# Expert rows kept as two planes, by lower and higher expert number, and added in two passes

## The chip, the cores and the metric

The kernel runs on one core of a Trainium2 chip. The metric is the time of one execution on the device in microseconds (us), as the median of several runs. The core's engines work side by side and meet only at semaphores: TensorE (PE in the profile; its weight loads are PEld), VectorE (DVE), ScalarE (ACT), GpSimd (POOL) and SyncE (SP), which mostly issues DMAs.

## The reference

One graph layer and one mixture-of-experts layer over N = 3125 nodes of D = 256 features, all float32:

```python
x = x + gnn(layernorm(x), W, edges)      # normalised adjacency times x @ W.T, 53125 edges with loops
t = layernorm(x)
probs = softmax(t @ router_w.T)          # 8 experts
rw, re = top_k(probs, 2)
rw = rw / max(rw.sum(-1), 1e-12)         # combine[n, re[n]] = rw[n], else 0
out = t
for e in range(8):
    h = gelu(t @ w1[e] + b1[e], exact)
    out = out + combine[:, e:e+1] * (h @ w2[e] + b2[e])
x = x + out
```

So each node gets two expert rows, each scaled by its own weight, on top of `x + t`. What matters for the change is the last line: for each node two rows of 256 numbers, computed by two different experts, are to be brought back to the node and added.

## The kernel before

The nodes lie in 25 tiles of 128 (`NT`, `P`); `X` holds them all, node 128t + p in partition p. After the graph layer comes the expert layer, in three steps.

Routing goes in five chunks of five tiles (`NB`, `BT`). `pick` (VectorE) finds the first and second expert of each node by probability, writes the two weights to `cw[:, t, 0:2]` and, behind each node's row in `rows16`, a note of two numbers: the number of the node's first row in the return buffer, and the first expert. POOL then writes each row with its note twice into the DRAM tensor `dispatched_rows`, into the regions of both experts (L684). When all counts are known, VectorE makes the list of tiles: 128 rows of one expert at a time, experts in order, MT = 56 tiles in all, the surplus ones at the end empty. `tab` holds per tile the expert number `ej`, `tiles` and `ends` per expert the number of tiles and its running sum.

The expert loop takes the 56 tiles in order. SP loads a tile's rows transposed (`load_rows`, L543; it waits for the tile eight back to be done) and half of the notes (`load_notes`, L465). TensorE multiplies with the first weights (L1501), ScalarE applies the activation (L845, L850), VectorE makes the second half-precision part (L1269), TensorE multiplies with the second weights (L1513), VectorE scales the result into one of YR = 6 buffers of `ysb` (`scale_rows`, L1278), and POOL sends its 128 rows with an indirect DMA to `expert_rows` in DRAM (L693). Where each row goes comes from the note (`read_notes`, once every eight tiles): row 2n + k of the buffer for node n, with k = 0 if the tile's expert is the node's first expert and 1 if not. `s_ret[u]` counts the returns of the buffer u, 16 for each. In the first 25 tiles POOL also forms `x + t` in `X` (`s_xup`).

The end: after its last row load SP waits for all returns and for TensorE, loads `expert_rows` in five DMAs of five tiles with both rows of each node side by side (2 KB in one piece), and then writes each chunk of five tiles out when it is finished. VectorE, behind its last `scale_rows`, waits for a chunk and adds, tile by tile, the first row and then the second; the second add of a tile waits for the first (`link` makes VectorE wait for the instruction it wraps). `s_fin` counts tiles that are finished. SP's part and VectorE's part:

```python
for u in range(YR):
    sp.wait_ge(s_ret[u], 16 * len(range(u, MT, YR)))
sp.wait_ge(s_y, MT)
...
    sp.dma_start(yplanes[...], planes[:, c * BT:(c + 1) * BT, :, :]).then_inc(s_planes[c], 16)

    link(dve.scalar_tensor_tensor(X[:, t, :], yplanes[:, t, 0, :], cw[:, t, 0:1], X[:, t, :], ALU.mult, ALU.add))
    dve.scalar_tensor_tensor(X[:, t, :], yplanes[:, t, 1, :], cw[:, t, 1:2], X[:, t, :], ...).then_inc(s_fin, 1)
```

Each engine runs its instructions in the order in which they stand in its block; there is no planner.

Of the kernel before, what the change touches and what calls it, by code (L numbers as in the profile page):

```python
# [15 lines left out]
F32 = mybir.dt.float32  # L16
# [7 lines left out]
P = 128  # L24


def gnn_moe(nc, x, src, dst, W, router_w, w1, b1, w2, b2, out):
# [40 lines left out]
    with ctx:  # L68
# [53 lines left out]
        RB = 3  # L122
        YR = 6
        HB = 3
# [3 lines left out]
        MT = (2 * N - NE) // P + NE  # L128
        assert MT % GT == 0 and MT // GT <= 7
        NGR = MT // GT  # L130
# [9 lines left out]
        xn2 = half(2 * BT * D * 2).bitcast(F32).rearrange("p (t d) -> p t d", d=D)  # L140
        yplanes = arena[:, 0:2 * NT * 2 * D].bitcast(F32).rearrange("p (t k d) -> p t k d", k=2, d=D)
        xts = half(XR * 2 * D).rearrange("p (u c n) -> p u c n", u=XR, n=P)
# [3 lines left out]
        ysb = half(YR * 2 * D).bitcast(F32).rearrange("p (u d) -> p u d", d=D)  # L146
        MOE = 2 * max(taken[0], 2 * NT * 2 * D)

# [45 lines left out]
        late = lay(second, 0, SECOND)  # L194
        wf = second[:, 0:2 * NE * 2 * KD * D].bitcast(F32).rearrange("p (e o w) -> p e o w", e=NE, o=2)
        wpass = arena[:, 0:2 * NE * 2 * KD * D].bitcast(F32).rearrange("p (e o w) -> p e o w", e=NE, o=2)
        assert NE * 2 * KD * D * 4 <= SECOND
# [41 lines left out]
        posI = moe(P, [NT, 2], I32)  # L239
        cw = moe(P, [NT, 2], F32)  # L240
        xgain = moe(P, [NT], F32)
        xshift = moe(P, [NT], F32)
# [144 lines left out]
        s_idx2 = sem("return_rows_known")  # L387
        s_planes = [sem(f"expert_rows_loaded_{c}") for c in range(NB)]
        s_fin = sem("outputs_ready")
# [78 lines left out]
        def _(sp):  # L468
# [76 lines left out]
            for g in range(NGR):  # L545
# [5 lines left out]
                for u in range(GT // 2, GT):  # L551
                    load_rows(g * GT + u, at[u])

            for u in range(YR):
                sp.wait_ge(s_ret[u], 16 * len(range(u, MT, YR)))
            sp.wait_ge(s_y, MT)
            planes = ybuf.rearrange("(t p k) d -> p t k d", p=P, k=2)
            for c in range(NB):
                sp.dma_start(yplanes[:, c * BT:(c + 1) * BT, :, :], planes[:, c * BT:(c + 1) * BT, :, :]).then_inc(s_planes[c], 16)
            for c in range(NB):  # L560
# [300 lines left out]
        def _(dve):  # L861
# [257 lines left out]
            def pick(c):  # L1119
                note = rows16[:, c % RB, :, 2 * D:ROW].bitcast(F32)  # L1120
                dve.wait_ge(s_exd, c + 1)
                if c >= RB:
                    dve.wait_ge(s_disp[c % RB], 16 * 2 * BT * (c // RB))
                link(dve.tensor_reduce(m12[:, 0, :], probs[:], AXX, ALU.add))
                link(dve.reciprocal(m12[:, 1, :], m12[:, 0, :]))
                link(dve.tensor_tensor(probs[:], probs[:], wide8(m12[:, 1, :]), ALU.mult))
                link(dve.tensor_reduce(m12[:, 0, :], probs[:], AXX, ALU.max))
                link(dve.tensor_tensor(eq[:], probs[:], wide8(m12[:, 0, :]), ALU.is_equal))
                link(dve.tensor_tensor(eq[:], eq[:], rev8[:], ALU.mult))
                link(dve.tensor_reduce(m12[:, 2, :], eq[:], AXX, ALU.max))  # L1130
                link(dve.tensor_tensor(hot1[:], rev8[:], wide8(m12[:, 2, :]), ALU.is_equal))
                dve.tensor_scalar(note[:, :, 1], m12[:, 2, :], -1.0, float(NE), ALU.mult, ALU.add)
                link(dve.scalar_tensor_tensor(picked[:], hot1[:], -4.0, probs[:], ALU.mult, ALU.add))
                link(dve.tensor_reduce(m12[:, 1, :], picked[:], AXX, ALU.max))
                link(dve.tensor_tensor(eq[:], picked[:], wide8(m12[:, 1, :]), ALU.is_equal))
                link(dve.tensor_tensor(eq[:], eq[:], rev8[:], ALU.mult))
                link(dve.tensor_reduce(m12[:, 2, :], eq[:], AXX, ALU.max))
                link(dve.tensor_tensor(hot2[:], rev8[:], wide8(m12[:, 2, :]), ALU.is_equal))
                link(dve.tensor_tensor(picked[:], hot1[:], hot2[:], ALU.add))
                if c == NB - 1:  # L1140
                    link(dve.tensor_scalar(picked[:, BT - 1, :], picked[:, BT - 1, :], live[:], None, ALU.mult))
                dve.tensor_copy(hots16[:], picked[:]).then_inc(s_hs, 1)
                link(dve.tensor_tensor(m12[:, 2, :], m12[:, 0, :], m12[:, 1, :], ALU.add))
                link(dve.tensor_scalar(m12[:, 2, :], m12[:, 2, :], 1e-12, None, ALU.max))
                link(dve.reciprocal(m12[:, 3, :], m12[:, 2, :]))
                dve.tensor_tensor(cw[:, c * BT:(c + 1) * BT, 0], m12[:, 0, :], m12[:, 3, :], ALU.mult)
                dve.tensor_tensor(cw[:, c * BT:(c + 1) * BT, 1], m12[:, 1, :], m12[:, 3, :], ALU.mult)
                dve.tensor_copy(note[:, :, 0].bitcast(I32), tok2[:, c * BT:(c + 1) * BT])
                link(dve.tensor_reduce(counts[:, 0, :], picked[:].rearrange("p q e -> p e q"), AXX, ALU.add))
                link(dve.tensor_tensor(carry[:], carry[:], counts[:, 0, :], ALU.add))  # L1150
                dve.tensor_copy(carry16[:, (c + 1) % 2, :], carry[:]).then_inc(s_hs, 1)
# [82 lines left out]
            link(dve.tensor_scalar(first, first, float(NE * REG), None, ALU.min))  # L1234
            dve.tensor_copy(rowI[:], first[0:1, :]).then_inc(s_list, 1)

            dve.wait_ge(s_list, 1)
# [21 lines left out]
            def read_notes(g):  # L1259
                at = slice(g * GT, (g + 1) * GT)  # L1260
                dve.wait_ge(s_inf[g], 16 * GT)
                link(dve.tensor_tensor(samef[:, at], infos[:, at, 1], ej[:, at], ALU.is_equal))
                link(dve.tensor_scalar(otherI[:, at], samef[:, at], -1.0, 1.0, ALU.mult, ALU.add))
# [8 lines left out]
            def scale_rows(j):  # L1272
# [3 lines left out]
                if j % GT == 0:  # L1276
# [3 lines left out]
                                         ALU.mult, ALU.add).then_inc(s_yd, 1)  # L1280

            chosen = [None]
            dve.wait_ge(s_b2, 16)
            for j in range(MT + LAG):
                if j < MT:
                    second_hidden(j)
                    if j % GT == 0:
                        read_notes(j // GT)
                if j >= LAG:
                    scale_rows(j - LAG)  # L1290

            for c in range(NB):
                dve.wait_ge(s_planes[c], 16)
                for q in range(BT):
                    t = c * BT + q
                    dve.wait_ge(s_xup, t + 1)
                    link(dve.scalar_tensor_tensor(X[:, t, :], yplanes[:, t, 0, :], cw[:, t, 0:1], X[:, t, :],  # L1297
                                                  ALU.mult, ALU.add))
                    dve.scalar_tensor_tensor(X[:, t, :], yplanes[:, t, 1, :], cw[:, t, 1:2], X[:, t, :],  # L1299
                                             ALU.mult, ALU.add).then_inc(s_fin, 1)  # L1300
# [244 lines left out]
```

## Time and profile before

| | us |
|---|---|
| median of 3 runs (lowest to highest) | 550.87 (550.61 to 552.05) |
| the profiled execution | 551.94 |
| its span, from the first to the last instruction | 550.2 |
| busy in it: PE, DVE, ACT, POOL | 391.2, 396.2, 268.1, 175.3 |

The profile is of one execution. All times in it count from the start of its span. A busy share is an average over stages that have different limits; a change to one stage is to be read in that stage, from its timeline and from the waits in front of its instructions. Rows of the timeline give the start, the length, the engine (SPq is the queue of DMAs that SP issues), the line of the kernel, the operation with its tiles and shapes, how many instructions are merged in the row, and in brackets the idle time before it with what ended that.

### The profile page before, as it was taken

To read this page: it belongs to the slowest core of one execution; us is meant where nothing else is said; L and a number is where in the kernel's file an instruction comes from. 1 tells how busy PE (TensorE), PEld (TensorE's weight loads), DVE (VectorE), ACT (ScalarE), POOL (GpSimd) and SP (SyncE) were. 2 spreads that over 40 slices of the span, in tenths; PEclk is the share of its full clock that TensorE was granted. 3 is DMA by queue.
4 is the path that set the end of the run, shared out by engine and by line. 5 is a ranking of instruction groups with operands and counts; after the bars stand their busy time and mean duration, and the time that the engine had idled before them with its cause. 6 is when DMAs were issued, how large, how long until landed. Compare 5 with 4: busy or idle time off the path is not lost.

```text
span 550.2 us, 12531 instructions
## 1 busy us (share of the span) xinstructions
PE 391.2 (71%) x3866; PEld 328.6 (60%) x3866; DVE 396.2 (72%) x901; ACT 268.1 (49%) x684; POOL 175.3 (32%) x213
## 2 busy tenths in 40 slices
PE   2255899557799999999999698500059999999100
PEld 1153787345699999999988498400047677777100
DVE  3999966699788888888657758799523555555196
ACT  0798069447455555555500297540046667776000
POOL 4146036550000000000000106777706887655300
PEclk9999579855699999999999755555578999999755
DMA  6911000038677575756792202225235887865396
GB/s 202 376 59 31 1 2 0 8 84 180 120 122 122 122 120 120 122 121 122 120 272 95 72 27 79 106 98 180 90 60 122 137 136 152 144 143 109 128 390 210
DMA packets 145863, 67.46 MB, mean 123 GB/s; under 512 B 122682, under 2 KB 138752, under 8 KB 145676
## 3 DMA queue, kind: packets, MB, share of 16 engines
q1 hardware_dynamic: 136012, 52.53, 41.2%
q0 software_dynamic: 5760, 14.14, 8.3%
q10 hardware_dynamic: 4032, 0.03, 0.6%
q8 instruction: 34, 0.56, 0.4%
q14 instruction: 25, 0.20, 0.1%
HBM read 21.18 MB, written 18.76 MB: 73 GB/s over the span
## 4 chain that ended last, share of the span: by engine, by line
PE 56%; DVE 14%; issue 9%; POOL 7%; DMA 6%; SPq 4%; ACT 2%; POOLq 0%; DVEq 0%; ACTq 0%
PE bank L1388 25%; PE bank L1501 7%; PE bank L1513 7%; POOL dispatched_rows L684 7%; PE bank L1406 5%; PE bank L1374 4%; DMA arena<-arena 3%; SPq L543 3%; PE bank L1342 3%; DVE X L1297 2%; DVE X L1299 2%; DVE second L923 2%; PE bank L1364 1%; DMA arena<-expert_rows 1%; ACT arena L763 1%
## 5 line engine op out<-in xcount | busy, mean ns | idle before, releaser
L1388 PE MATMUL bank<-arena 128*128 128x256 f16 x1250 | 150.2, 274 | 2.2 <-DMA arena<-arena 2.2
L763 ACT ACTIVATE arena<-bank 128x400 f16<-128x400 f32 x200 | 88.2, 507 | 82.9 <-PE bank L1406 75.8
L1388 PEld LDWEIGHTS bank<-arena 128*128 128x128 f16 x1250 | 118.8, 98 | 15.6 <-issue 2.4
L1501 PE MATMUL bank<-arena 128*128 128x128 f16 x672 | 61.7, 229 | 36.1 <-DMA arena<-dispatched_rows 33.4
L1072 DVE SCALAR_TENSOR_TENSOR X<-bank,rsdown,X 128x256 f32<-128x256 f32 x125 | 58.0, 479 | 31.8 <-PE bank L1388 31.8
L1501 PEld LDWEIGHTS bank<-arena 128*128 x672 | 49.2, 100 | 48.6 <-issue 38.8
L693 POOL DMA_INDIRECT expert_rows<-arena x56 | 56.9, 1016 | 44.9 <-DVE arena L1278 34.8
L1406 PE MATMUL bank<-second,arena 128*128 128x100 f16 x800 | 59.1, 227 | 15.4 <-DVE second L1063 11.9
L1269 DVE SCALAR_TENSOR_TENSOR arena<-arena 128x256 f16<-128x256 f32 x56 | 27.8, 498 | 55.4 <-ACT arena L850 53.5
L1406 PEld LDWEIGHTS bank<-second,arena 128*128 128x128 f16 x800 | 51.2, 108 | 20.7 <-ACT arena L763 9.6
L684 POOL DMA_INDIRECT dispatched_rows<-arena x50 | 51.0, 1020 | 34.8 <-DVE arena L1116 20.1
L1063 DVE TENSOR_TENSOR arena<-iotah,second 128x2048 f16<-128x2048 f16 x50 | 60.8, 1216 | 1.5 <-PE bank L1406 1.4
L646 POOL MEMSET done<- 1x1 f32 x1 | 0.1, 88 | 191.1 <-DVE X L1072 191.1
L845 ACT ACTIVATE arena<-bank,arena 128x128 f32<-128x128 f32 x112 | 45.1, 453 | 29.4 <-PE bank L1501 25.4
L1513 PE MATMUL bank<-arena 128*128 x336 | 48.4, 279 | 3.6 <-DVE arena L1269 3.0
L1063 DVE TENSOR_TENSOR second<-keytab,second 128x1600 f16<-128x1600 f16 x50 | 49.2, 983 | 0.0
L1513 PEld LDWEIGHTS bank<-arena 128*128 128x128 f16 x336 | 28.1, 98 | 15.7 <-issue 5.6
L1342 PE MATMUL bank<-second 128*64 128x50 f16 x416 | 25.1, 223 | 11.1 <-DVE second L923 10.4
L1342 PEld LDWEIGHTS bank<-second 128*64 128x64 f16 x416 | 22.5, 149 | 13.9 <-DVE second L923 13.5
L850 ACT ACTIVATE arena<-arena 128x256 f16<-128x256 f32 x56 | 28.4, 508 | 1.8
L923 DVE TENSOR_TENSOR second<-iotah,second 128x1024 f16<-128x1024 f16 (+1 forms) x52 | 28.7, 618 | 0.5 <-PE bank L1342 0.5
L635 POOL TENSOR_TENSOR X<-X,second 128x256 f32 x25 | 18.1, 725 | 32.5 <-ACT second L755 32.2
(276 smaller groups left out, 530.9 us busy)
## 6 DMA issues: line engine op xcount, KB each, us to landing
arena<-expert_rows SPq DMA_DIRECT2D x5, 1280.0 KB, 12.3
arena<-in_L_ffn_w SPq DMA_DIRECT2D x16, 256.0 KB, 5.9
second<-in_L_ffn_w SPq DMA_DIRECT2D x16, 256.0 KB, 3.8
X<-in_x SPq DMA_DIRECT2D x4, 768.0 KB
out<-X SPq DMA_DIRECT2D x4, 640.0 KB
dispatched_rows<-arena SPq DMA_DIRECT2D x9, 130.0 KB
arena<-in_L_ffn_b SPq DMA_DIRECT2D x1, 1024.0 KB, 5.6
arena<-dispatched_rows SPq DMA_TRANSPOSE x56
```

What stands on the lines that cost most here:

```text
L684: pool.indirect_dma_start(xs, bass.IndirectOffsetOnAxis(posI[:, t, w:w + 1], 0), rows16[:, c % RB, q, :].bitcast(I32), None, bounds_check= ...
L693: pool.indirect_dma_start(ybuf, bass.IndirectOffsetOnAxis(idxI[:, j:j + 1], 0), ysb[:, j % YR, :], None, bounds_check=2 * NP - 1, oob_is_e ...
L763: act.activation(CNT[:, t % 2, :].rearrange("p (a d) -> p a d", a=NT)[:, :, g * SD:(g + 1) * SD], bank[g % CB][:, 0:NT * SD].rearrange("p ...
L845: act.activation(hidf[:, j % 2, f * P:(f + 1) * P], bank[j % HB][:, f * P:(f + 1) * P], ACT.Gelu, bias=b1t[:, f, j:j + 1], scale=tab[:, 0, ...
L923: last = dve.tensor_tensor(hot[:, b % DR, :, :].rearrange("p w (c b) -> p w c b", b=2), iotah[:, 0:c].rearrange("p (c b) -> p c b", b=2).u ...
L1063: last = dve.tensor_tensor(hot[:, s, :, :].rearrange("p w (c b) -> p w c b", b=2), table.rearrange("p (c b) -> p c b", b=2).unsqueeze(1).t ...
L1072: dve.scalar_tensor_tensor(X[:, a, :], half_slot(n), rsdown[:, a:a + 1], X[:, a, :], ALU.mult, ALU.add).then_inc(s_aa, 1)
L1342: last = mm(bank[7][0:DL, 0:DH], srclows[:, b % DR, c, :], srchighs[:, b % DR, c, :], start=False, stop=False)
L1388: last = mm(half_slot(n), AT[:, d % (2 * BT), c * BT + q, :], H[:, s, d, :], start=(j == 0 and s == 0), stop=(j == BT - 1 and s == 1))
L1406: last = mm(bank[g % CB][:, 0:NT * SD].rearrange("p (a d) -> p a d", a=NT)[:, :, w * GROUP:(w + 1) * GROUP], hotlow[:, g // SPS, g % SPS * ...
L1501: last = mm(bank[j % HB][:, f * P:(f + 1) * P], wparts[:, bass.ds(expert[j], 1), 0, sw, k * D + f * P:k * D + (f + 1) * P].rearrange("p e ...
L1513: last = mm(bank[3 + j % 4][:, 0:D], hid[:, j % HB, sh, k * P:(k + 1) * P], wparts[:, bass.ds(expert[j], 1), 1, sw, k * D:(k + 1) * D].rea ...
```

## The change

The row's place in the return buffer no longer goes by first and second choice but by expert number: k = 0 for the node's lower expert, 1 for the higher. `pick` keeps both expert numbers of every node (as `revs`, 8 minus the number) and notes their larger value, the lower expert's. `read_notes` compares it with the tile's own (`ejrev`). `order_weights`, eight small VectorE operations on 128 x 25 numbers behind tile 4, sorts the two weights into `cwlow` and `cwhigh`.

No lower expert can be expert 7. VectorE therefore counts, per buffer, the tiles that lie before `ends` of the seventh expert (`early_tiles`, `returnsI`); SP loads the seven counts into registers, waits for so many returns, and loads the lower rows into `ylow` (where the weights were before they were split). After all returns it loads the higher rows into `yhigh`. Each load takes 1 KB of every 2 KB in DRAM. VectorE adds all lower rows, waits for the last of those once, and adds the higher rows. `ysb` has seven buffers instead of six, so that 56 tiles fill each one eight times.

The diff without the declarations of the small tiles and semaphores:

```diff
-        YR = 6
+        YR = 7
-        yplanes = arena[:, 0:2 * NT * 2 * D].bitcast(F32).rearrange("p (t k d) -> p t k d", k=2, d=D)
+        yhigh = arena[:, 0:2 * NT * D].bitcast(F32).rearrange("p (t d) -> p t d", d=D)
+        ylow = second[:, 0:2 * NT * D].bitcast(F32).rearrange("p (t d) -> p t d", d=D)
...
+            planes = ybuf.rearrange("(t p k) d -> p t k d", p=P, k=2)
+            sp.wait_ge(s_lowlist, 1)
+            returns = [sp.value_load(returnsI[0:1, u:u + 1], min_val=16, max_val=16 * (MT // YR)) for u in range(YR)]
+            for u in range(YR):
+                sp.wait_ge(s_ret[u], returns[u])
+            for c in range(NB):
+                sp.dma_start(ylow[:, c * BT:(c + 1) * BT, :], planes[:, c * BT:(c + 1) * BT, 0, :]).then_inc(s_low[c], 16)
             for u in range(YR):
                 sp.wait_ge(s_ret[u], 16 * len(range(u, MT, YR)))
             sp.wait_ge(s_y, MT)
-            planes = ybuf.rearrange("(t p k) d -> p t k d", p=P, k=2)
             for c in range(NB):
-                sp.dma_start(yplanes[:, c * BT:(c + 1) * BT, :, :], planes[:, c * BT:(c + 1) * BT, :, :]).then_inc(s_planes[c], 16)
+                sp.dma_start(yhigh[:, c * BT:(c + 1) * BT, :], planes[:, c * BT:(c + 1) * BT, 1, :]).then_inc(s_high[c], 16)
...
-                link(dve.tensor_reduce(m12[:, 2, :], eq[:], AXX, ALU.max))
-                link(dve.tensor_tensor(hot1[:], rev8[:], wide8(m12[:, 2, :]), ALU.is_equal))
-                dve.tensor_scalar(note[:, :, 1], m12[:, 2, :], -1.0, float(NE), ALU.mult, ALU.add)
+                link(dve.tensor_reduce(revs[:, at, 0], eq[:], AXX, ALU.max))
+                link(dve.tensor_tensor(hot1[:], rev8[:], wide8(revs[:, at, 0]), ALU.is_equal))
...
+                dve.tensor_tensor(note[:, :, 1], revs[:, at, 0], revs[:, at, 1], ALU.max)
...
             dve.tensor_copy(rowI[:], first[0:1, :]).then_inc(s_list, 1)
+            link(dve.tensor_scalar(early_tiles[:], jtab[0:1, :], ends[0:1, NE - 2:NE - 1], 16.0, ALU.is_lt, ALU.mult))
+                dve.tensor_reduce(returnsI[:], early_tiles[:].rearrange("p (a u) -> p u a", u=YR), AXX,
+                                  ALU.add).then_inc(s_lowlist, 1)
+            dve.tensor_scalar(ejrev[:], ej, -1.0, float(NE), ALU.mult, ALU.add)
...
-                link(dve.tensor_tensor(samef[:, at], infos[:, at, 1], ej[:, at], ALU.is_equal))
+                link(dve.tensor_tensor(samef[:, at], infos[:, at, 1], ejrev[:, at], ALU.is_equal))
...
+            def order_weights():
+                lower, upper, a, b = (order[:, i, :] for i in range(4))
+                link(dve.tensor_tensor(lower, revs[:, :, 0], revs[:, :, 1], ALU.is_gt))
+                link(dve.tensor_scalar(upper, lower, -1.0, 1.0, ALU.mult, ALU.add))
+                dve.tensor_tensor(a, cw[:, :, 0], lower, ALU.mult)
+                link(dve.tensor_tensor(b, cw[:, :, 1], upper, ALU.mult))
+                link(dve.tensor_tensor(cwlow[:], a, b, ALU.add))
+                dve.tensor_tensor(a, cw[:, :, 0], upper, ALU.mult)
+                link(dve.tensor_tensor(b, cw[:, :, 1], lower, ALU.mult))
+                link(dve.tensor_tensor(cwhigh[:], a, b, ALU.add))
...
+                    if j == GT // 2:
+                        order_weights()
...
+            dve.wait_ge(s_xup, NT)
             for c in range(NB):
-                dve.wait_ge(s_planes[c], 16)
-                for q in range(BT):
-                    t = c * BT + q
-                    dve.wait_ge(s_xup, t + 1)
-                    link(dve.scalar_tensor_tensor(X[:, t, :], yplanes[:, t, 0, :], cw[:, t, 0:1], X[:, t, :],
-                                                  ALU.mult, ALU.add))
-                    dve.scalar_tensor_tensor(X[:, t, :], yplanes[:, t, 1, :], cw[:, t, 1:2], X[:, t, :],
+                dve.wait_ge(s_low[c], 16)
+                for t in range(c * BT, (c + 1) * BT):
+                    last = dve.scalar_tensor_tensor(X[:, t, :], ylow[:, t, :], cwlow[:, t:t + 1], X[:, t, :],
+                                                    ALU.mult, ALU.add)
+            link(last)
+            for c in range(NB):
+                dve.wait_ge(s_high[c], 16)
+                for t in range(c * BT, (c + 1) * BT):
+                    dve.scalar_tensor_tensor(X[:, t, :], yhigh[:, t, :], cwhigh[:, t:t + 1], X[:, t, :],
                                              ALU.mult, ALU.add).then_inc(s_fin, 1)
```

## Rows read from the trace of the kernel before

**Rows 1.** The page, part 4: the chain that ended last, share of the span by engine.

```profile
PE 56%; DVE 14%; issue 9%; POOL 7%; DMA 6%; SPq 4%; ACT 2%; POOLq 0%; DVEq 0%; ACTq 0%
```

**Rows 2.** Timeline of the end, all engines: start, length (us), engine, line, operation, tiles, [idle before].

```profile
500.45 0.97 POOL L693 DMA_INDIRECT expert_rows<-arena  x1 [1.91 <-DVE arena L1278]
...
512.17 0.48 DVE L1278 SCALAR_TENSOR_TENSOR arena<-bank,arena 128x256 f32<-128x256 f32 x1 [0.35 <-PE bank L1513]
...
514.75 0.97 POOL L693 DMA_INDIRECT expert_rows<-arena  x1 [0.30 <-issue]
516.91 7.50 SPq L559 DMA_DIRECT2D arena<-expert_rows  x5
523.17 0.48 DVE L1297 SCALAR_TENSOR_TENSOR X<-arena,X 128x256 f32<-128x256 f32 x1 [10.51 <-DMA arena<-expert_rows]
523.68 0.48 DVE L1299 SCALAR_TENSOR_TENSOR X<-arena,X 128x256 f32<-128x256 f32 x1
524.09 0.48 DVE L1297 SCALAR_TENSOR_TENSOR X<-arena,X 128x256 f32<-128x256 f32 x1
...
545.68 0.48 DVE L1299 SCALAR_TENSOR_TENSOR X<-arena,X 128x256 f32<-128x256 f32 x1
...
547.16 0.92 SPq L567 DMA_DIRECT2D out<-X  x1
```

**Rows 3.** Timeline of VectorE in the expert loop: first and last of five in a row.

```profile
425.82 0.48 DVE L1278 SCALAR_TENSOR_TENSOR arena<-bank,arena 128x256 f32<-128x256 f32 x1
...
427.40 0.48 DVE L1278 SCALAR_TENSOR_TENSOR arena<-bank,arena 128x256 f32<-128x256 f32 x1
```

**Rows 4.** SP's lines L543 and L502 (ns min/median/max, starts), and its waits (total, times, longest).

```profile
L543 SPq DMA_TRANSPOSE arena<-dispatched_rows x56: 1188/1192/2193, 399.9 to 501.2; - x56
...
L502 SPq TENSOR_LOAD <-roundsI x1: 473/473/473, 55.3 to 55.3; - x1
L502 SPq FUSED_REGOPS  x1: 192/192/192, 55.8 to 55.8; - x1
...
SPq L555 <- DMA expert_rows<-arena: 11.8, 2, 10.4
```

**Rows 5.** Stretches: length, busy PE, PEld, DVE, ACT, POOL, PEclk, DMA share, GB/s.

```profile
18.00:20.00 2.00, 0.00 (x0) 0.00 (x0) 1.89 (x4) 1.42 (x7) 0.00 (x0) 1.00 1.09 383
516.90:518.90 2.00, 0.00 (x0) 0.00 (x0) 0.00 (x0) 0.00 (x0) 0.00 (x0) 0.50 0.41 63
520.00:521.00 1.00, 0.00 (x0) 0.00 (x0) 0.00 (x0) 0.00 (x0) 0.00 (x0) 0.50 1.05 410
537.00:539.00 2.00, 0.00 (x0) 0.00 (x0) 1.93 (x6) 0.00 (x0) 0.00 (x0) 0.50 1.09 386
```

**Rows 6.** Timeline of VectorE before and in the first expert tiles.

```profile
407.18 0.48 DVE L1269 SCALAR_TENSOR_TENSOR arena<-arena 128x256 f16<-128x256 f32 x1 [14.07 <-ACT arena L850]
409.17 0.17 DVE L1262 TENSOR_TENSOR arena<-arena 128x8 f32<-128x8 f32 x1 [1.50 <-DMA arena<-dispatched_rows]
409.37 0.17 DVE L1263 TENSOR_SCALAR arena<-arena 128x8 int32<-128x8 f32 x1
...
417.40 0.48 DVE L1269 SCALAR_TENSOR_TENSOR arena<-arena 128x256 f16<-128x256 f32 x1 [1.70 <-ACT arena L850]
```

**Rows 7.** Timelines of VectorE and POOL in the dispatch stage, from 389.

```profile
389.04 4.07 DVE L1170 SCALAR_TENSOR_TENSOR arena<-second,arena 128x512 f16<-128x512 f32 x6 [0.23 <-DVE arena L1241]
...
389.82 1.48 POOL L684 DMA_INDIRECT dispatched_rows<-arena  x1 [0.30 <-issue]
```

**Rows 8.** Two stretches (columns as in rows 5) and two tiles on TensorE's timeline.

```profile
414.00:416.00 2.00, 2.00 (x18) 1.75 (x17) 0.88 (x2) 0.76 (x2) 1.68 (x2) 0.50 0.59 150
470.00:490.00 20.00, 19.48 (x196) 14.47 (x195) 10.88 (x27) 14.18 (x33) 10.81 (x11) 1.00 0.80 141
...
414.50 1.49 PE L1501 MATMUL bank<-arena 128*128 128x128 f16 x12
...
416.79 0.83 PE L1501 MATMUL bank<-arena 128*128 128x128 f16 x12
```

More of the change, by code:

```diff
@@ L128, in gnn_moe @@
         MT = (2 * N - NE) // P + NE
-        assert MT % GT == 0 and MT // GT <= 7
+        assert MT % GT == 0 and MT // GT <= 7 and MT % YR == 0
         NGR = MT // GT
@@ L146, in gnn_moe @@
         ysb = half(YR * 2 * D).bitcast(F32).rearrange("p (u d) -> p u d", d=D)
-        MOE = 2 * max(taken[0], 2 * NT * 2 * D)
+        MOE = 2 * max(taken[0], 2 * NT * D)
         wrows = sb("wrows", [P, NH, WIN], F32)
@@ L195, in gnn_moe @@
         wf = second[:, 0:2 * NE * 2 * KD * D].bitcast(F32).rearrange("p (e o w) -> p e o w", e=NE, o=2)
+        ylow = second[:, 0:2 * NT * D].bitcast(F32).rearrange("p (t d) -> p t d", d=D)
+        assert NT * D * 4 <= SECOND
         wpass = arena[:, 0:2 * NE * 2 * KD * D].bitcast(F32).rearrange("p (e o w) -> p e o w", e=NE, o=2)
@@ L240, in gnn_moe @@
         cw = moe(P, [NT, 2], F32)
+        revs = moe(P, [NT, 2], F32)
+        order = moe(P, [4, NT], F32)
+        cwlow = moe(P, [NT], F32)
+        cwhigh = moe(P, [NT], F32)
+        early_tiles = moe(1, [MT], F32)
+        returnsI = moe(1, [YR], I32)
+        ejrev = moe(P, [MT], F32)
         xgain = moe(P, [NT], F32)
@@ L387, in gnn_moe @@
         s_idx2 = sem("return_rows_known")
-        s_planes = [sem(f"expert_rows_loaded_{c}") for c in range(NB)]
+        s_lowlist = sem("returns_of_lower_experts_known")
+        s_low = [sem(f"rows_of_lower_experts_loaded_{c}") for c in range(NB)]
+        s_high = [sem(f"rows_of_higher_experts_loaded_{c}") for c in range(NB)]
         s_fin = sem("outputs_ready")
@@ L1120, in pick @@
                 note = rows16[:, c % RB, :, 2 * D:ROW].bitcast(F32)
+                at = slice(c * BT, (c + 1) * BT)
                 dve.wait_ge(s_exd, c + 1)
@@ L1136, in pick @@
                 link(dve.tensor_tensor(eq[:], eq[:], rev8[:], ALU.mult))
-                link(dve.tensor_reduce(m12[:, 2, :], eq[:], AXX, ALU.max))
-                link(dve.tensor_tensor(hot2[:], rev8[:], wide8(m12[:, 2, :]), ALU.is_equal))
+                link(dve.tensor_reduce(revs[:, at, 1], eq[:], AXX, ALU.max))
+                link(dve.tensor_tensor(hot2[:], rev8[:], wide8(revs[:, at, 1]), ALU.is_equal))
                 link(dve.tensor_tensor(picked[:], hot1[:], hot2[:], ALU.add))
@@ L1235, in _ @@
             dve.tensor_copy(rowI[:], first[0:1, :]).then_inc(s_list, 1)
+            link(dve.tensor_scalar(early_tiles[:], jtab[0:1, :], ends[0:1, NE - 2:NE - 1], 16.0, ALU.is_lt, ALU.mult))
+            with nc.allow_low_precision(reason="sums of small exact integers"):
+                dve.tensor_reduce(returnsI[:], early_tiles[:].rearrange("p (a u) -> p u a", u=YR), AXX,
+                                  ALU.add).then_inc(s_lowlist, 1)
+            dve.tensor_scalar(ejrev[:], ej, -1.0, float(NE), ALU.mult, ALU.add)
             dve.wait_ge(s_list, 1)
```

## The prediction, made before the change was run

> **What bounds the kernel now.** The chain of waits comes first: over the whole span it is mostly TensorE, 56% [rows 1], but the change touches none of that, so I read only the stage it touches, the end. In the timeline of the end [rows 2], see a hole between two VectorE lines. The last expert tile is scaled at 512.17; VectorE's next instruction, the first add of a returned row, starts at 523.17 and had waited 10.51 us for a DMA. In the hole, POOL issues its last return at 514.75, SP issues the first load of the returned rows at 516.91, and that load's first chunk (1.31 MB) needs 6.2 us to be usable. Then VectorE is the chain: 25 tiles with two adds each, from 523.17 to 546.16 (545.68 + 0.48), 22.99 us, and the last output follows it to the span's end at 550.2, 4.04 us later. So the end is a wait of 10.51 us followed by 23 us of adds that could not start, because both rows of a token were loaded together and only after the very last return. Half of the adds need not wait: a token's lower expert is never expert 7. Routing the reference's inputs gives 6, 7, 6, 7, 7, 7, 7 and 6 tiles for experts 0 to 7: tiles 0 to 46 hold all lower rows, 47 to 52 are expert 7, and 53 to 55 are empty.
>
> **The adds, in pitch.** An add lasts 0.48 us, but what counts is the distance between starts. Now each tile's second add waits for its first (`link`): 523.17 to 523.68 is 0.51; the next tile's first add has nothing to wait for: 523.68 to 524.09 is 0.41 [rows 2]. In the expert loop five unlinked instructions of the same width stand back to back from 425.82 to 427.40, four steps of 0.395 [rows 3]. The new code links once between the two planes, so all 50 adds go at about 0.405. One plane is 24 x 0.405 + 0.48 = 10.2 us.
>
> **The low plane.** SP issues its last transposing row load at 501.2, some 1.2 long, and is free at 502.4; today it then waits 10.4 us in one wait for returns [rows 4]. The change puts there, in the same queue: a wait for the list (made in the routing stage, long past), seven register loads, seven waits, five DMAs. The only register load with a range check on SP took 0.473 + 0.192 = 0.67 us [rows 4]; seven in line are 4.7, until 507.1. The bounds are 0.7 (all overlapped) and 4.7; I take 4.7. The waits cost nothing then: tile 46's return was issued at 500.45 and the last tile's, issued at 514.75, was back 2.2 us later [rows 2], so 46 is back near 503. Behind these waits SP holds nothing but the final loads and outputs, which can't go before 516.91 anyway.
>
> A chunk is now 0.655 MB in pieces of 1 KB instead of 2 KB. Today's chunk takes 6.2 us, of which the first two move little (63 GB/s) and the rest run at 410 [rows 2, 5]. At the start, loads of weights in 1 KB rows moved 383 GB/s, and near the end output, also 1 KB rows, 386 [rows 5]: the smaller piece costs 6%, not half. So a half-size chunk lands between 3.1 us (half) and 6.2 us (all); I take 4.5, as only the data halves. The first low chunk is there at 511.6 (510.2 to 513.3), VectorE wants it at 512.6, and the next follow every 0.655 MB / 384 GB/s = 1.7 us while VectorE takes 5 x 0.405 = 2.03 a chunk. Low adds: 512.6 to 522.8, nearly filling the hole.
>
> **The high plane.** Issued at 516.91 as now; its first chunk lands at 521.4 (520.0 to 523.1) and is wanted at 522.8. High adds: 522.8 + 0.05 for the link to 533.05. The tail as now, 4.04: span 537.1. The transfers must keep up: from the first low data at 507.1 + 1.5 = 508.6 there are three planes (low, high, output) of 3.28 MB and about 0.5 MB of returns, 10.3 MB; at 384 GB/s 26.9 us, done at 535.5, just inside the adds' path.
>
> **What else it adds.** Three small operations before the table selections: about 0.2 us apart as [rows 6] shows for such ones, 0.6 us in all; VectorE sits idle 14.07 us before its first expert tile [rows 6], so nothing (0.6 if that cover were gone). `order_weights`, eight operations behind tile 4: at most 8 x 0.2 = 1.6 us, in front of `scale_rows(2)`, whose return waits on POOL for it; before tile 5 VectorE is idle 1.70 us [rows 6], so nothing, or 1.6 if a neighbour were late. In `pick` a five-column operation leaves and one comes, behind the handover to TensorE: zero, either way by under 0.2 us a chunk [rows 6], and what follows is paced by POOL's dispatch. Seven result buffers instead of six only relax `scale_rows`; the trace shows no wait of it on returns, so zero gain. The weight-selection and note edits change operands, not counts.
>
> **The one contact with POOL.** The low adds now run beside POOL's last three returns; today VectorE is idle there. The nearest row: while VectorE ran six two-input adds in a row from 389.04, one dispatch on POOL took 1.48 us [rows 7], against 0.97 for a return [rows 2]. So a return may cost 0 to 0.5 more, three of them 0 to 1.5, and the high plane that much later. It has 1.4 us of room. The worst of all: 1.5 late and a first high chunk of 6.2 us, there at 524.6 instead of the wanted 522.8. So the bounds of what contact and landing add to the path are 0 and 1.8 us (a late first low chunk, 0.7, lies within). I take 0.8, near the middle: no row is nearer to either end. Below nothing there is no room: VectorE's 50 adds and the tail are 24.4 us from 512.6 on.
>
> The Trainium skill, "SBUF — State Buffer", section "Who interferes with whom", says that a VectorE instruction with two SBUF inputs contends with a GpSimd instruction that reads SBUF, and that whoever came first holds the port while the other blocks. Taken for the whole train of adds, that speaks against the placing of the low adds; the row above shows 0.5 us, not a whole train, and the result it would give is rival three.
>
> **Sum.** Span 537.1 + 0.8 = 537.9, against 550.2: 12.3 us less. The profiled execution took 551.94 for its span of 550.2; it would be 539.6. The runs' median is 550.87, 1.07 below the profiled one, so 538.6. About 0.3% (1.7 us) is what a measurement of this kernel can tell from no change.
>
> **Rivals.**
> 1. Transfers become the bound. Loads, returns and output mix for 28 us without a pause, and no row shows 1 KB pieces both ways at once. At 10% under 384, 346 GB/s, 10.3 MB need 29.8 us: data until 538.4, about 1 us to the end, span 539.4, time 540.1. For it: the margin is only about a microsecond. Against: mixed 2 KB loads and 1 KB output today hold near the loads' rate. Chance 0.17.
> 2. The early load isn't early: if SP passes the low waits only with the last returns, both planes load from 516.91, the low adds start at 521.4, 20.3 us of adds, span 545.8, time 546.5. For it: the wait values come from a table, and slots are mixed over seven semaphores, so one late tile holds all. Against: 47 tiles, the last back near 503. Chance 0.04.
> 3. POOL blocked for the whole train: of the last returns two go out only from 522.8, 0.97 + 0.30 apart [rows 2], the last at 524.1, back 2.2 later at 526.3; the first high chunk lands at 530.8, high adds to 541.0, span 545.0, time 545.7. Against: [rows 7]. Chance 0.04.
> 4. Slower: TensorE's clock. `order_weights` stands at tile 4, and around tile 4 the granted clock was at the lower level, 0.50 (1.2 of 2.4 GHz), for 414 to 416; two tiles' starts lie 2.29 us apart there, while at 1.00 (470 to 490) 196 matmuls, 18 a tile, pass in 20 us: 1.84 a tile [rows 8]. A tile at the lower level costs 0.45 more. TensorE had stood waiting before it fell, and a delayed VectorE could lengthen that wait. From 28 such tiles on the saving of 12.3 is gone, from 32 on the kernel is slower by over 0.3%; with all of the 50 left it would be 538.6 + 22.5 = 561. For it: the place. Against: 1.6 us of delay in 1.70 of idle, and the clock came back at once. Chance 0.02.
>
> **Chances.** Forecast 0.70 (537.8 to 539.6), rival one 0.17 (to 542), two and three 0.04 each, four 0.02, something unseen 0.03, half of it without effect or slower. The range, 537.0 to 542.5, holds the forecast with its bounds and rival one. Faster by over 0.3%: 0.95; within: 0.02; slower: 0.03.
>
> **What the profile after would show.** Five loads of low rows on SP from about 507, before POOL's last returns; no wait of 10 us in front of the first add; 25 low adds from 512.6 and 25 high ones from about 522.9, at 0.405; outputs every 2 us, the last near 534. If the register loads are cheap, the low loads stand near 503, and nothing else changes. If the adds show waits for DMA between chunks, the transfers bind, rival one. If POOL's last return stands after 516, the port does. I am wrong if the expert loop itself ends elsewhere than at 512.6, for all of the sum starts there.

## The result, and the profile after

| | before | after |
|---|---|---|
| median (lowest to highest), us | 551.46 (550.61 to 552.36) | 543.49 (542.76 to 544.23) |
| profiled execution: span, us | 550.2 | 541.1 |
| span from the first add of a returned row to the end | 27.0 | 28.3 |

The ratio of the times is 0.9857 (95% interval 0.9841 to 0.9874): 8.0 us saved, where 12.3 were forecast. The forecast's span was 537.9; it is 541.1. The sign and the place are right, a third of the saving is missing.

The timeline of the end of the changed kernel, the counterpart of [rows 2] (start, length in us, engine, line, operation, tiles; in brackets the idle time before it and what ended that). L1301 scales an expert tile, L710 returns it, L571 loads the low plane, L1332 adds it, L576 loads the high plane, L1338 adds that, L581 writes the output:

```profile
507.04 4.57 SPq L571 DMA_DIRECT2D second<-expert_rows  x5
...
512.38 0.48 DVE L1301 SCALAR_TENSOR_TENSOR arena<-bank,arena 128x256 f32<-128x256 f32 x1 [0.35 <-PE bank L1552]
...
512.78 2.06 DVE L1332 SCALAR_TENSOR_TENSOR X<-second,arena,X 128x256 f32<-128x256 f32 x5
513.69 1.21 POOL L710 DMA_INDIRECT expert_rows<-arena  x1 [0.30 <-issue]
515.20 0.97 POOL L710 DMA_INDIRECT expert_rows<-arena  x1 [0.30 <-issue]
515.28 2.07 DVE L1332 SCALAR_TENSOR_TENSOR X<-second,arena,X 128x256 f32<-128x256 f32 x5 [0.44 <-DMA second<-expert_rows]
517.72 6.03 DVE L1332 SCALAR_TENSOR_TENSOR X<-second,arena,X 128x256 f32<-128x256 f32 x15 [0.37 <-DMA second<-expert_rows]
520.88 4.34 SPq L576 DMA_DIRECT2D arena<-expert_rows  x5
525.06 10.11 DVE L1338 SCALAR_TENSOR_TENSOR X<-arena,X 128x256 f32<-128x256 f32 x25 [1.31 <-DMA arena<-expert_rows]
527.15 8.41 SPq L581 DMA_DIRECT2D out<-X  x5
```

The hole of 10.51 us is gone: the low adds start at 512.78. But look at the distance between POOL's last return (515.20) and SP's high loads (520.88): 5.7 us. Before, the same two rows stood at 514.75 and 516.91, 2.2 apart [rows 2]. The chain that ended last names it, and SP's waits show one of 6.4 us for returns (total, times, longest):

```profile
515.20 5.53 DMA expert_rows<-arena
```

```profile
SPq L573 <- DMA expert_rows<-arena: 9.1, 3, 6.4
```

Stretches of one or two microseconds (columns as in [rows 5]; the last one is GB/s) show what the DMA engines did:

```profile
512.00:513.00 1.00, 0.22 (x3) 0.00 (x0) 0.65 (x3) 0.00 (x0) 0.59 (x1) 1.00 0.95 318
513.00:514.00 1.00, 0.00 (x0) 0.00 (x0) 1.00 (x4) 0.00 (x0) 0.69 (x2) 1.00 0.79 236
...
518.00:519.00 1.00, 0.00 (x0) 0.00 (x0) 1.00 (x4) 0.00 (x0) 0.00 (x0) 0.50 1.09 376
519.00:520.00 1.00, 0.00 (x0) 0.00 (x0) 1.00 (x3) 0.00 (x0) 0.00 (x0) 0.50 0.53 177
520.00:521.00 1.00, 0.00 (x0) 0.00 (x0) 1.00 (x4) 0.00 (x0) 0.00 (x0) 0.50 0.09 30
521.00:522.00 1.00, 0.00 (x0) 0.00 (x0) 1.00 (x3) 0.00 (x0) 0.00 (x0) 0.50 0.03 8
...
530.00:531.00 1.00, 0.00 (x0) 0.00 (x0) 1.00 (x4) 0.00 (x0) 0.00 (x0) 0.50 1.10 389
...
538.00:539.00 1.00, 0.00 (x0) 0.00 (x0) 0.00 (x0) 0.00 (x0) 0.00 (x0) 0.50 1.08 383
```

They were full, mostly with low-plane data, until about 519, moved almost nothing from 520 to 522, and from 527 to 539 ran without a pause at 380 to 389 GB/s: high plane and output, back to back. So from the late high loads on, the transfers set the end, and the last output follows VectorE's last add (525.06 + 10.11 = 535.17) by 5.9 us instead of 4.0.

Two theories for the 5.7 us. **Transfers:** the completion of the last return waits on the DMA engines behind low-plane data that was queued before it. **POOL held:** VectorE's adds, which now run beside POOL's last returns, keep POOL from finishing them, whatever the transfers do; POOL's rows (1.21 and 0.97) don't say so, but its lengths are rough.

### The profile page after: what moved, and what is told of

It is laid out like the page before. It is cut to its first block, busy times and chain, and to the rows that moved or that the text cites. A ratio compares the mean times of both kernels' runs of the same rounds, so it can differ in the third digit from the quotient of the medians.

```text
span 541.1 us, 12569 instructions
## 1 busy us (share of the span) xinstructions
PE 389.9 (72%) x3866; PEld 327.1 (60%) x3866; DVE 396.5 (73%) x912; ACT 268.1 (50%) x684; POOL 175.7 (32%) x213
## 4 chain that ended last, share of the span: by engine, by line
PE 56%; DVE 15%; issue 8%; DMA 7%; POOL 4%; SPq 4%; ACT 4%; POOLq 0%; ACTq 0%; DVEq 0%
PE bank L1427 25%; PE bank L1540 8%; PE bank L1552 7%; PE bank L1445 5%; POOL dispatched_rows L701 4%; PE bank L1413 4%; DMA arena<-arena 3%; SPq L554 3%; PE bank L1381 3%; DVE second L940 2%; DVE X L1338 1%; PE bank L1403 1%; ACT arena L780 1%; DMA arena<-expert_rows 1%; DMA expert_rows<-arena 1%
## 5 line engine op out<-in xcount | busy, mean ns | idle before, releaser
L710 POOL DMA_INDIRECT expert_rows<-arena x56 | 57.3, 1022 | 45.1 <-DVE arena L1301 34.7
L1445 PE MATMUL bank<-second,arena 128*128 128x100 f16 x800 | 57.6, 223 | 16.5 <-DVE second L1080 11.6
L1445 PEld LDWEIGHTS bank<-second,arena 128*128 128x128 f16 x800 | 49.8, 106 | 21.8 <-ACT arena L780 10.7
L1301 DVE SCALAR_TENSOR_TENSOR arena<-bank,arena 128x256 f32<-128x256 f32 x56 | 26.7, 478 | 3.4 <-issue 2.4
```

The lines of the kernel that those rows point to most:

```text
L710: pool.indirect_dma_start(ybuf, bass.IndirectOffsetOnAxis(idxI[:, j:j + 1], 0), ysb[:, j % YR, :], None, bounds_check=2 * NP - 1, oob_is_e ...
L1445: last = mm(bank[g % CB][:, 0:NT * SD].rearrange("p (a d) -> p a d", a=NT)[:, :, w * GROUP:(w + 1) * GROUP], hotlow[:, g // SPS, g % SPS * ...
```

## The experiments

### Both planes late

The early load alone is taken back; planes, order of adds and everything else stay.

```diff
-            sp.wait_ge(s_lowlist, 1)
-            returns = [sp.value_load(...) for u in range(YR)]
-            for u in range(YR):
-                sp.wait_ge(s_ret[u], returns[u])
-            for c in range(NB):
-                sp.dma_start(ylow[:, c * BT:(c + 1) * BT, :], planes[:, c * BT:(c + 1) * BT, 0, :]).then_inc(s_low[c], 16)
             for u in range(YR):
                 sp.wait_ge(s_ret[u], 16 * len(range(u, MT, YR)))
             sp.wait_ge(s_y, MT)
+            for c in range(NB):
+                sp.dma_start(ylow[:, c * BT:(c + 1) * BT, :], planes[:, c * BT:(c + 1) * BT, 0, :]).then_inc(s_low[c], 16)
```

> The changed kernel with both planes loaded only after all returns (five low chunks, then five high ones); nothing loads while the last returns are under way, and the adds still go as 25 low, one link, 25 high. Both theories: the last return is back about 2.1 us after its issue, near 517.2; first low chunk at 521.4, 50 adds to 541.8, span about 546 (five slower than the changed kernel's 541.1, four faster than before). If the early load is worth nothing in the end, the span stays at 541.

Ratio to before 0.9948 (0.9934 to 0.9963), median 548.69, span 546.7. Its last return and the loads behind it:

```profile
514.72 0.97 POOL L706 DMA_INDIRECT expert_rows<-arena  x1 [0.30 <-issue]
516.97 4.17 SPq L570 DMA_DIRECT2D second<-expert_rows  x5
```

With no load under way the return is back after 2.25 us. The early load is worth about 5 us of the 8; half-size chunks and unlinked adds are the rest.

### VectorE idle beside the last returns

```diff
             dve.wait_ge(s_xup, NT)
+            dve.wait_ge(s_high[0], 16)
```

> The changed kernel with VectorE idle during the last returns: it waits for the first high chunk before its low adds; the low loads are as they were. T: last return still back near 520.7, high loads issued there, adds from about 525 to 545.3, span about 549.5. P: with no adds beside POOL the last return is back near 517.2, adds from 521.5 to 541.8, span about 546.

Span 548.6 (one execution). The last two returns, the high loads, and VectorE's first add:

```profile
513.95 0.97 POOL L710 DMA_INDIRECT expert_rows<-arena  x1 [0.30 <-issue]
515.23 0.97 POOL L710 DMA_INDIRECT expert_rows<-arena  x1 [0.31 <-issue]
520.39 4.30 SPq L576 DMA_DIRECT2D arena<-expert_rows  x5
524.56 9.99 DVE L1333 SCALAR_TENSOR_TENSOR X<-second,arena,X 128x256 f32<-128x256 f32 x25 [11.44 <-DMA arena<-expert_rows]
```

Not one add ran beside POOL, and the return still came back only 5.2 us after its issue. Of the low plane's 3.28 MB, 1.35 MB passed the DMA engines in that time (q1 is SP's queue; packets, MB, share of 16 engines, 515.2 to 520.4):

```profile
q1 hardware_dynamic: 1364, 1.35, 73.6%
```

So the delay does not need the adds; in the changed kernel it is made by the transfers. POOL's second-to-last return lasts 0.97 here and 1.21 with adds beside it: that contact costs 0.24 us in the changed kernel.

### Two chunks early, VectorE idle

The dose: two of the five low chunks early, three behind the returns, VectorE idle as above (by the same line, not shown again).

```diff
-            for c in range(NB):
+            for c in range(2):
                 sp.dma_start(ylow[:, c * BT:(c + 1) * BT, :], planes[:, c * BT:(c + 1) * BT, 0, :]).then_inc(s_low[c], 16)
             for u in range(YR):
                 sp.wait_ge(s_ret[u], 16 * len(range(u, MT, YR)))
             sp.wait_ge(s_y, MT)
+            for c in range(2, NB):
+                sp.dma_start(ylow[:, c * BT:(c + 1) * BT, :], planes[:, c * BT:(c + 1) * BT, 0, :]).then_inc(s_low[c], 16)
```

> The changed kernel with VectorE idle until the first high chunk, and only two of the five low chunks loaded early; the other three are loaded after all returns, ahead of the high ones. If the last return waits for the low data to drain: two chunks (1.31 MB from about 508.5) are drained by 513.5, before the last return is issued near 515, so it is back 2.2 us after its issue, near 517.3, as with no early load, and not at 520.4 as with five early chunks. If any early load delays it by the same amount: near 520.4. The span says nothing here (adds start late on purpose, near 528).

This execution's expert loop ended 2.8 us later than the changed kernel's, so its rows are read from its own last return, at 517.73:

```profile
517.73 0.97 POOL L712 DMA_INDIRECT expert_rows<-arena  x1 [0.31 <-issue]
519.95 1.51 SPq L576 DMA_DIRECT2D second<-expert_rows  x3
```

Back after 2.2 us, as with no early load. The DMA queues (q0 is POOL's, q1 SP's; packets, MB, share of 16 engines) in 516 to 518 of this kernel, where the low data had drained,

```profile
q0 software_dynamic: 80, 0.07, 9.8%
q1 hardware_dynamic: 1, 0.00, 0.0%
```

and in 518 to 520 of the changed kernel, where the returns' last packets, nearly without bytes, pass only as the low plane runs out:

```profile
q1 hardware_dynamic: 556, 0.55, 78.0%
q0 software_dynamic: 93, 0.00, 2.9%
```

The delay goes with what is still queued, not with the early load as such. The Trainium skill, "DMA: Bandwidth & Descriptors", section "Issuing engines are not separate DMA queues", says that DMAs of all issuing engines run on the same 16 DMA engines and interleave; these three runs agree, with 2.2 us where nothing of the early load was left, and 5.2 where 1.35 MB of it still had to pass. In what order the engines take the packets of the two queues, no run here shows.

### Wait only for returns that carry rows

The last three tiles are empty; the high plane doesn't need them. SP counts tiles before the end of the eighth expert as the kernel does for the seventh.

```diff
-            sp.wait_ge(s_lowlist, 1)
+            sp.wait_ge(s_lowlist, 2)
...
+            link(dve.tensor_scalar(real_tiles[:], jtab[0:1, :], ends[0:1, NE - 1:NE], 16.0, ALU.is_lt, ALU.mult))
+            dve.tensor_reduce(realI[:], real_tiles[:].rearrange("p (a u) -> p u a", u=YR), AXX, ALU.add).then_inc(s_lowlist, 1)
...
+            real = [sp.value_load(realI[0:1, u:u + 1], min_val=16, max_val=16 * (MT // YR)) for u in range(YR)]
             for u in range(YR):
-                sp.wait_ge(s_ret[u], 16 * len(range(u, MT, YR)))
+                sp.wait_ge(s_ret[u], real[u])
```

> The changed kernel, whose high plane waits only for the returns of tiles that hold rows (0 to 52) and not for those of the three empty ones; two more VectorE operations in the table stage, seven more register loads on SP behind the low loads (4 us, to about 515.6). T: tile 52's return, issued at 510.6, also sits behind low data that was queued before it, back near 517 to 518, high loads issued about 3 us earlier than 520.9, span 538 to 539.5. If only empty returns are slow, or P holds: tile 52 is back by 513, high loads at 515.6, span 537.1 to 537.6.

Ratio to before 0.9787 (0.9763 to 0.981), median 540.11, span 538.7.

```profile
509.75 0.97 POOL L713 DMA_INDIRECT expert_rows<-arena  x1 [0.34 <-issue]
...
514.86 4.12 DVE L1339 SCALAR_TENSOR_TENSOR X<-second,arena,X 128x256 f32<-128x256 f32 x10 [0.86 <-DMA second<-expert_rows]
516.45 5.90 SPq L579 DMA_DIRECT2D arena<-expert_rows  x5
519.27 4.05 DVE L1339 SCALAR_TENSOR_TENSOR X<-second,arena,X 128x256 f32<-128x256 f32 x10 [0.29 <-DMA second<-expert_rows]
523.35 9.99 DVE L1345 SCALAR_TENSOR_TENSOR X<-arena,X 128x256 f32<-128x256 f32 x25
```

As the transfers have it: tile 52's return, issued at 509.75, also needed until 516.4, 6.6 us, so a return with rows is held too. SP had its seven extra counts at 515.4 and then still stood 0.8 us in the wait for returns:

```profile
SPq L576 <- DMA expert_rows<-arena: 0.8, 1, 0.8
```

The high adds follow the low ones without a pause (519.27 + 4.05 is 523.32), because the high plane goes out 4.4 us earlier (this execution's expert loop also ended 0.8 earlier, at 511.54). What is left are the low adds' waits for their own plane, 0.86 and 0.29 us.

### Registers loaded ahead: a miss

If low data is what holds the return, loading it earlier should free it. First try: the seven register loads, two at a time, moved between the row loads of tiles 16 to 47.

```diff
+            returns = []
             for g in range(NGR):
...
+                if g == 2:
+                    sp.wait_ge(s_lowlist, 1)
+                if 2 <= g < 6:
+                    returns += [sp.value_load(returnsI[0:1, u:u + 1], ...) for u in range(2 * g - 4, min(2 * g - 2, YR))]
...
-            sp.wait_ge(s_lowlist, 1)
-            returns = [sp.value_load(returnsI[0:1, u:u + 1], ...) for u in range(YR)]
```

> The changed kernel with SP's seven register loads moved into its row loads of tiles 16 to 47, so that the low loads are issued near 503.5 instead of 507.0. Theory T (the last return's completion sits behind low-plane data on the DMA engines): the low data has drained by about 515, the last return is back near 517.3 instead of 520.8, no add waits, span 537.1 to 538.0. Rival P (VectorE's adds hold POOL's descriptor writing, whatever the transfers do): last return back near 520.7 as in the changed kernel, span 540.5 to 541.5.

Ratio to before 0.9928 (0.9902 to 0.9954), median 548.57, spread over 544.06 to 550.07: slower than the changed kernel by 5 us, which neither theory had. The expert loop ended at 515.13 instead of 512.38; whether that is the moved loads' doing stays open, since the execution with two chunks early, whose loop was not touched, ended it at 515.15. What is new is POOL's last return:

```profile
515.53 9.98 DVE L1336 SCALAR_TENSOR_TENSOR X<-second,arena,X 128x256 f32<-128x256 f32 x25
516.44 1.21 POOL L714 DMA_INDIRECT expert_rows<-arena  x1 [0.30 <-issue]
517.95 8.40 POOL L714 DMA_INDIRECT expert_rows<-arena  x1 [0.30 <-issue]
527.63 4.20 SPq L580 DMA_DIRECT2D arena<-expert_rows  x5
```

8.40 us instead of 0.97, until 526.35, when the train of adds had ended (515.53 + 9.98 = 525.51). The low chunks were early enough now for 25 adds in a row, and POOL's last return got no turn. The return before it, 0.9 us into the same train, took only 1.21; why that one got through, no run shows. So both mechanisms exist; the changed kernel shows the first, and the likely reason is that its low chunks are late, which leaves VectorE pauses in which POOL gets through: its last return began at 515.20, in the pause from 514.84 to 515.28. The next two runs test that without the moved loads.

### One register load, and one with pauses between chunks

```diff
-            returns = [sp.value_load(returnsI[0:1, u:u + 1], min_val=16, max_val=16 * (MT // YR)) for u in range(YR)]
+            returns = nc.values_load_multi_w_load_instructions(
+                returnsI[0:1, :], engines=(mybir.EngineType.SP,), min_val=16, max_val=16 * (MT // YR))[1]
```

> The changed kernel with one register load of all seven counts in place of seven; the range checks stay, the row loads are untouched; the low loads go out near 504.5 instead of 507.0. Transfers alone (the last return's completion only sits behind low data): low data drained by about 515, last return back near 517.5, span 537 to 538. Transfers and POOL held (a train of low adds without a gap keeps POOL from running its last return): the low chunks come in time, so the train has no gap, POOL's last return lasts until the train ends near 522.8, high loads near 524.5, high adds to 539, span 543 to 545, slower than the changed kernel although its loads are earlier.

Ratio to before 0.991 (0.9878 to 0.9942), median 547.88, span of the profiled one 546.6:

```profile
513.79 9.98 DVE L1333 SCALAR_TENSOR_TENSOR X<-second,arena,X 128x256 f32<-128x256 f32 x25
514.70 1.21 POOL L711 DMA_INDIRECT expert_rows<-arena  x1 [0.30 <-issue]
516.21 8.40 POOL L711 DMA_INDIRECT expert_rows<-arena  x1 [0.30 <-issue]
525.87 4.27 SPq L577 DMA_DIRECT2D arena<-expert_rows  x5
```

8.40 us again. The loads came less early than expected: the one load took 1.06 us and its seven range checks 1.8 more, so that the first low load stands at 505.89, not 504.5. (The nine executions lie in two groups, three at 542.6 to 543.5 and six at 547.4 to 548.4; that the lower group is the one where POOL got its turn is likely, but only the upper was profiled.) Then the same with one line moved, so that VectorE waits for its own last add after every five:

```diff
                 for t in range(c * BT, (c + 1) * BT):
                     last = dve.scalar_tensor_tensor(X[:, t, :], ylow[:, t, :], ...)
-            link(last)
+                link(last)
```

> As the kernel with one register load, and VectorE waits for its own last add after every chunk of five low adds (about 0.1 us of pause each, 0.4 in all). If POOL is held by the train and a pause lets it in: its last return lasts about 2 us at most, is back by 518.5, span 537.5 to 539. If a pause of 0.1 us is too short for that: as without pauses, 543 to 545. Transfers alone: 537.5 to 538.5, as without pauses.

Ratio to before 0.9858 (0.9824 to 0.9892), median 542.6, span 540.2:

```profile
512.88 10.47 DVE L1333 SCALAR_TENSOR_TENSOR X<-second,arena,X 128x256 f32<-128x256 f32 x25
513.77 1.22 POOL L711 DMA_INDIRECT expert_rows<-arena  x1 [0.30 <-issue]
515.29 1.01 POOL L711 DMA_INDIRECT expert_rows<-arena  x1 [0.30 <-issue]
520.00 4.41 SPq L577 DMA_DIRECT2D arena<-expert_rows  x5
```

Pauses that lengthen the train by 0.5 us bring POOL's return from 8.40 to 1.01. That part of the expectation held, by POOL's row; the intervals of the two ratios overlap a little. The rest did not: the return came back at 520.0, not by 518.5, and the span is 540.2, not 537.5 to 539. SP issued its first low load only at 506.24, 0.8 us before the changed kernel, and the low data, which I had expected to be drained by 515, ran until after 518. The first mechanism held the return: it took 4.7 us.

### Both cures

One register load each, and the high plane waits for filled tiles alone (the edits of two runs above together).

> One register load for the low counts and one for the counts of tiles that hold rows; the high plane waits for tiles 0 to 52 alone. Tile 52's return is issued near 510.6, before the train of adds, and the low data has drained by about 515: back by 515, high loads then, no add waits, adds 512.8 to 533.1, span 537.0 to 537.6 by both theories (the shortfall of the changed kernel is then all in the wait for the returns). If the span stays above 539, the transfers as such bind: output and high plane at 384 GB/s.

Ratio to before 0.9781 (0.9753 to 0.9808), median 538.95, span 536.8: 4.5 us better than the changed kernel, 12.3 than before.

```profile
509.52 0.97 POOL L715 DMA_INDIRECT expert_rows<-arena  x1 [0.33 <-issue]
...
511.64 9.98 DVE L1341 SCALAR_TENSOR_TENSOR X<-second,arena,X 128x256 f32<-128x256 f32 x25
...
514.06 8.40 POOL L715 DMA_INDIRECT expert_rows<-arena  x1 [0.30 <-issue]
515.68 4.97 SPq L581 DMA_DIRECT2D arena<-expert_rows  x5
521.65 9.98 DVE L1347 SCALAR_TENSOR_TENSOR X<-arena,X 128x256 f32<-128x256 f32 x25
```

POOL's last return is held for 8.40 us here too, until 522.46, just behind the one wait between the two planes' adds, and nobody waits for it. All 50 adds stand in one piece, from 511.64 to 531.63. With neither mechanism on the path the forecast's sum is met but for the tail: the last scaled tile started at 511.24, 0.93 before the forecast's 512.17, so by the sum the span should be 536.2. It is 536.8; the adds ended 0.5 us earlier than by the sum, but the tail is 5.2 instead of 4.0. The transfers, with some 10 MB to move in all, were busy until 535.3, 3.7 us behind the last add.

### The adds unlinked, alone

The kernel before, with five first adds, one wait, five second adds per chunk.

```diff
+                dve.wait_ge(s_xup, (c + 1) * BT)
                 for q in range(BT):
                     t = c * BT + q
-                    dve.wait_ge(s_xup, t + 1)
-                    link(dve.scalar_tensor_tensor(X[:, t, :], yplanes[:, t, 0, :], cw[:, t, 0:1], X[:, t, :], ...))
+                    last = dve.scalar_tensor_tensor(X[:, t, :], yplanes[:, t, 0, :], cw[:, t, 0:1], X[:, t, :], ...)
+                link(last)
+                for q in range(BT):
+                    t = c * BT + q
```

> The kernel before, with the adds of each chunk reordered: five first adds, one wait, five second adds, instead of a wait between the two adds of each tile. Loads as before. 50 adds at 0.405 and five pauses of 0.1: 20.8 us instead of 23.0, from 523.2 to 543.9, span about 548 (2.2 less); this part of the change alone. If the chain of two adds per tile cost nothing: 550.2.

Ratio 0.9956 (0.994 to 0.9973), median 548.51.

```profile
522.01 2.06 DVE L1297 SCALAR_TENSOR_TENSOR X<-arena,X 128x256 f32<-128x256 f32 x5 [10.52 <-DMA arena<-expert_rows]
...
540.44 2.07 DVE L1302 SCALAR_TENSOR_TENSOR X<-arena,X 128x256 f32<-128x256 f32 x5
```

All adds in 20.5 us (522.01 to 542.51) instead of 22.99. This part of the change gives 2.4 us by itself (0.44% of 551.3).

## Why the prediction was right and wrong

**What bounds the end.** Right: the hole of 10.51 us is filled, and the run with both planes late (span 546.7) shows that the early load is what fills it.

**The adds.** Right: 25 in 10.11 us, a distance of 0.40, where 0.405 was taken.

**SP's register loads.** Right: the low loads stand at 507.04, where 507.1 was taken. A single load was cheaper (0.27 us, where 0.473 was taken), but with the steps between them seven fill the time from 502.7 to 506.8. They began 0.3 us later than taken and cost 0.09 less each, so that the match to 0.1 is in part luck:

```profile
L567 SPq TENSOR_LOAD <-arena x7: 260/269/488, 502.7 to 506.3; - x7
L567 SPq FUSED_REGOPS  x7: 147/147/163, 503.0 to 506.6; - x7
```

**The low plane's pace.** Too fast. 1.7 us a chunk took the full 384 GB/s for the low loads; in 512 to 514 the engines moved only 318 and 236 in all. What slowed them there stays open: no packet of POOL's queue passed in these two microseconds. The adds paused 0.44 and 0.37 us, 0.81 together, beyond the 0.7 allowed for a late chunk.

**The high plane: the step that failed.** "Issued at 516.91 as now". The 2.2 us from the last return to its return were read on idle DMA engines [rows 2] and carried over to engines that still had about half of 3.28 MB of loads to move. The half megabyte of returns was in the sum of bytes, as a load on the loads; that the loads are also in front of the returns was in no term. The bound of 1.5 us came from POOL's side of that contact, and POOL's side did cost only 0.24. Measured: issue at 520.88, 4.0 us late, of which 0.2 is the later loop end, 0.24 POOL's, and 3.5 the return's completion (5.7 instead of 2.2). The first high chunk then took 4.2 us (4.5 forecast), and VectorE waited 1.31.

**The tail.** Forecast 4.04, measured 5.9. The transfers, rival one, did become the bound, but not by the rate that was to decide it: 380 to 389 GB/s were moved, as taken. They bound because they stood almost idle from 520 to 522 and had some 6.5 MB to go, high plane and output.

Together: loop end 0.2 later, pauses 0.8, wait for the high plane 1.3, tail 1.9, makes 4.2; adds slightly faster, -0.2; 537.1 + 4.0 = 541.1. The forecast had allowed 0.8 of these 4.0, with 1.8 as its bound for contact and landing; the term for the return's completion behind the loads alone was 3.5.

**What it adds besides.** The small operations hid as forecast: the last expert tile was scaled at 512.38, against 512.17 before, and where nothing was edited in the loop that instruction stood between 511.0 and 515.2 in single executions, so the 0.2 can't be told from no change.

**Rival three, POOL held for the whole train.** It had 0.04, on the strength of one row with 1.48 us [rows 7]. In the changed kernel it did not happen; in two of its neighbours it did, at the full price. That row was of six adds in a row, each twice as wide; 25 without a pause are another case, and no row of before shows one. The Trainium skill, "SBUF — State Buffer", section "Who interferes with whom", has a VectorE instruction with two SBUF inputs contend with a GpSimd instruction that reads SBUF, and calls the shared port pair an exclusive lock. The runs go further: some 20 of them back to back held POOL's last return for 8.40 us, and with a pause every five it took 1.01; but the return before it, beside the same train, took only 1.21, so not every one is held.

**Rival four** stayed away: the granted clock in the expert loop was 1.00 from 424 to 503, as before.

## What to carry to other kernels

A latency that was read on idle DMA engines does not hold when a change puts loads in front of it: before a load is moved earlier, list what small transfer the path waits for next, and price it behind what of that load is still to move then. Here waiting for fewer things helped more than starting earlier: without the wait for three empty returns the median was 3.4 us lower, more than any of the edits that sped up the loads gained. And a long train of VectorE instructions beside POOL's last DMAs needs a pause in it, or nothing behind them that waits.

## What the runs showed of the hardware

- 25 two-input adds without a pause held a POOL indirect DMA for 8.40 us (0.97 alone); a wait after every five brought it to 1.01. The return before it, beside the same train, took 1.21.
- A return issued while 1.35 MB of a 3.28 MB load still had to pass came back after 5.2 us, behind a load of 1.31 MB that had drained after 2.2, with no load after 2.25. The last packets of the returns carry almost no bytes (93 packets, 0.00 MB).
- Seven register loads one behind the other took 0.27 us each, where the single one before took 0.47.
- An edit that loads earlier can be slower: 548.57 and 547.88 us, against 543.49.
